# Two-layer transformer block: rope tables made on chip, both pre-norms folded into weights, masks written first, score steps interleaved, a new order of steps

## The chip, the cores and the metric

The kernel runs on the 8 cores of one Trainium2 chip. Each core takes one of 8 sequences of 512 tokens and runs the same program; nothing is exchanged between cores. The metric is the device time of the slowest core in microseconds (us). Engines: PE multiplies matrices, DVE (VectorE) and ACT (ScalarE) work on elements, POOL (GpSimd) helps, SP issues transfers. PE writes into PSUM, eight banks of 128 x 512 f32; DVE and ACT read the banks, POOL cannot.

## What is computed

Cut to its core (C = 128 channels, 16 heads of 8, 4 experts, top 2):

```
x = x + retention(layernorm(x))      # layer 1
    q, k = rope(h Wq), rope(h Wk); v = h Wv
    out = (q k^T / sqrt(8) * decay[n-m], causal) v        # no softmax
    out = groupnorm_per_head(out) * gn_weight + gn_bias ; out @ Wo
x = x + ffn_block(layernorm(x))      # layer 2; z = layernorm(x)
    h = rms(z) * n1_w
    q, k = rms_per_head(h wq) * qn_w, rms_per_head(h wk) * kn_w ; v = h wv
    z = z + softmax(q k^T / sqrt(8), causal) v @ wo       # first 32 columns of the product set to 0
    xf = rms(z) * n2_w
    wts = top-2 of softmax(xf gate_w^T), renormalized
    z + wts0*E0(xf) + wts1*E1(xf) + wts2*E2(xf) + wts3*E3(xf)    # gelu and silu networks
```

## The kernel before

**Tiles.** 512 tokens are four tiles of 128 (t = 0 to 3). Everything is f32 (a f32 product stands as two PE records); scores take q and k split into a high and a low part and stacked, so that a head uses 32 rows (`stack_q`, `stack_k`, then transposed to `q_s`, `k_s` in f32r). Four heads j = 0..3 lie in the four groups of 32 rows of the array.

**The order.** One table, `TABLE`, lists steps; every engine walks it and does its share of each step, in that order, so the table is each engine's queue, and `places()` gives each step its PSUM bank: the one whose reader stands earliest in the table. A PE step first waits until that reader is done (`fill`). `filled` counts finished banks in table order. `WM n` is n matmuls over zeros into a free bank: no data depends on them.

**Layer 1.** `LN` gives the statistics of tiles 0,1 and 2,3 on DVE, POOL takes the root by a power (`lead_y`), DVE writes the normalized rows `nat`; `XT` transposes them on PE, ACT copies them to `cT`; `Q1 t` multiplies by Wq, Wk, Wv (128 x 384). `RP t` on DVE rotates with tables of cosines and sines (`sb_rope`, two transfers of 512 KB, decay included); `HI` (ACT) and `LO` (DVE) make the stacks, `S1 s t` transposes them, `SC t pair` makes the scores of two heads j (8 short matmuls), masked by DVE (even j) and by ACT and POOL (odd j). `RO` multiplies with v and the state, `N1`, `GV`, `GR`, `GN` are the group norm, `ON` the transpose back into `cT`, `WO1` the product with Wo.

**Between the layers.** `X1 h` on DVE adds the residual, takes the statistics, and gives two variances; POOL takes the root `h_y`; `HN` on DVE writes the twice-normalized rows, `H` transposes them on PE, ACT copies them with n1_w into `cT`; `Q2 t` multiplies by wq, wk, wv. `HV`, `HR`, `RM` are the norm per head, `HI 2`, `LO 2`, `S2` stack again.

**Layer 2.** `MX t x pair` makes the scores of tile t for the row maxima (keys 0 to t, four or two banks) and then adds -1e30 above the diagonal by a matmul `idb` x `negb`; DVE reduces each bank (`mneg`). `MT` transposes the maxima, ACT copies, `SH` (SP) sends them by a small transfer into the rows of `q_s`, so that `EX t x kp pair` gives shifted scores (keys by rows), on which ACT does the exponential and POOL the mask. `PV` multiplies with v, `OT`, `N2` divide, `AO`, `WO2` project, `Y`, `T2`, `T3` are residual and norm, `XF` the transpose. `GT`, `GX`, `RT` are the router (DVE and POOL), `G`, `U`, `L1`, `L2`, `L3`, `D3`, `U3`, `U0` the experts in chunks of tiles (0,1), (3), (2), `DA`, `DB` their last products, `OUT` the stores.

Of the kernel before, what the change touches and what calls it, by code (L numbers as in the profile page):

```python
# [40 lines left out]
FMAX = float(np.finfo(np.float32).max)  # L41
BANKS = 8
# [25 lines left out]
WM 32, CL 1, LN 0, XT 0, Q1 0, LN 1, Q1 1, XT 1, Q1 2, RP 0, RP 1, Q1 3, CL 0, HI 1 0 0  # L68
HI 1 1 0, V1 0, HI 1 0 1, LO 1 1 0, HI 1 1 1, RP 2, QT 0, LO 1 0 1, V1 1, QT 1, LO 1 0 0, LO 1 1 1, V1 2, S1 1 0
RP 3, S1 0 1, S1 0 0, HI 1 1 2, ST 0, ST 1, LO 1 1 2, S1 1 1, ST 2, HI 1 0 2, LO 1 0 2, SC 0 0, SC 0 1, S1 1 2  # L70
S1 1 3, S1 0 2, SC 1 0, SC 1 1, RO 0, SC 2 1, SC 2 0, N1 0, GV 0, S1 0 3, GR 0, RO 1, QT 2, WM 2
GN 0, N1 1, GV 1, SC 3 0, GR 1, GN 1, V1 3, SC 3 1, ON 0, RO 2, ON 1, WO1 0, WO1 1, RO 3
WM 4, X1 0, X1 1, N1 2, HN 0, HN 1, H 0, GV 2, H 1, GR 2, Q2 0, GN 2, HV 0, Q2 1
WM 5, HR 0, WQ 0, ON 2, HV 1, WQ 1, HR 1, RM 0, RM 1, HI 2 1 0, HI 2 0 0, HI 2 1 1, HI 2 0 1, LO 2 0 0
WM 10, LO 2 1 0, LO 2 0 1, WO1 2, S2 0 0, S2 1 0, LO 2 1 1, X1 2, S2 0 1, Z 0, S2 1 1, MX 0 1 0, MX 0 1 1, HN 2
MX 0 0 1, MX 1 1 1, MT 0 1, H 2, MX 1 1 0, Q2 2, SH 0 1, Q2 3, MX 0 0 0, EX 0 1 0 0, HV 2, MT 0 0, WQ 2, HR 2
RM 2, SH 0 0, EX 0 1 0 1, MX 1 0 1, WM 12, HI 2 0 2, MT 1 1, HI 2 1 2, Z 1, LO 2 0 2, LO 2 1 2, MX 1 0 0, EX 0 0 0 0, SH 1 1
EX 0 0 0 1, S2 0 3, S2 1 2, S2 1 3, MT 1 0, EX 1 1 0 0, EX 1 1 0 1, MX 3 0 1, SH 1 0, PV 0 0 0, PV 0 1 0, EX 1 0 0 0, OT 0, MX 3 0 0
EX 1 0 0 1, WM 8, MX 3 1 0, MT 3 0, PV 1 0 0, MX 3 1 1, S2 0 2, SH 3 0, EX 3 0 1 0, PV 1 1 0, N2 0, OT 1, MT 3 1, N2 1
EX 3 0 1 1, MX 2 1 0, AO 0, WM 2, EX 3 0 0 0, SH 3 1, WO2 0, Y 0, T2 0, EX 3 0 0 1, EX 3 1 0 1, MX 2 0 0, WM 5, T3 0  # L80
EX 3 1 1 1, MX 2 0 1, XF 0, PV 3 0 0, G 0, Z 2, MT 2 0, MX 2 1 1, PV 3 0 1, SH 2 0, EX 3 1 0 0, EX 3 1 1 0, U 0, MT 2 1
H1 0, EX 2 0 0 1, SH 2 1, PV 3 1 0, EX 2 0 1 1, EX 2 0 1 0, EX 2 0 0 0, GT 0, PV 3 1 1, OT 3, EX 2 1 1 0, EX 2 1 0 1, EX 2 1 0 0, EX 2 1 1 1
D3 0, L1 0, N2 3, PV 2 0 0, PV 2 0 1, PV 2 1 0, PV 2 1 1, AO 1, U0 0, GX 0, OT 2, WO2 1, N2 2, L2 0
AO 2, U3 0, Y 1, T2 1, T3 1, XF 1, WO2 2, L3 0, Y 2, T2 2, RT 0, T3 2, DA 0, U 1
GT 1, DA 1, XF 2, L1 1, G 1, GX 1, U 2, L1 2, G 2, D3 1, RT 1, L2 1, U0 1, D3 2
U3 1, H1 1, GT 2, H1 2, GX 2, U3 2, DB 0, RT 2, U0 2, L2 2, DA 3, DA 2, OUT 0, L3 1
L3 2, DB 1, OUT 1, DB 2, OUT 2
"""
ORDER = [(s.split()[0], *map(int, s.split()[1:])) for line in TABLE.strip().splitlines() for s in line.split(",") if s.strip()]
# [36 lines left out]
def ordinals():  # L126
# [8 lines left out]
    for step in ORDER:  # L135
# [41 lines left out]
def tables():  # L177
# [7 lines left out]
    loc = np.arange(T) % 128  # L185
# [1006 lines left out]
```

## Time and profile before

| | before |
|---|---|
| median of 3 runs | 117.37 us (117.19 to 117.98) |
| span of the profiled execution | 115.0 us (slowest core; 113.8 to 115.0) |
| PE busy | 103.2 us (90%), 1206 matmuls |
| DVE busy | 81.7 us (71%), 276 |
| ACT busy | 68.4 us (59%), 175 |
| POOL busy | 40.3 us (35%), 81 |
| matmuls over zeros | 80, of which 32 at the start |

The span runs from the first to the last instruction of the slowest core; the measured time of a run lies 2 to 3 us above it. Busy time counts time in which an instruction of the engine was running; PE's records overlap, so a busy PE may still take more or less work in the same time.

### The profile page before, as it was taken

To read this page: it belongs to the slowest core of one execution; us is meant where nothing else is said; L and a number is where in the kernel's file an instruction comes from. 1 tells how busy PE (TensorE), PEld (TensorE's weight loads), DVE (VectorE), ACT (ScalarE), POOL (GpSimd) and SP (SyncE) were. 2 spreads that over 40 slices of the span, in tenths; PEclk is the share of its full clock that TensorE was granted. 3 is DMA by queue.
4 is the path that set the end of the run, shared out by engine and by line. 5 is a ranking of instruction groups with operands and counts; after the bars stand their busy time and mean duration, and the time that the engine had idled before them with its cause. 6 is when DMAs were issued, how large, how long until landed. Compare 5 with 4: busy or idle time off the path is not lost.

```text
span 115.0 us, 3194 instructions; the slowest of 8 cores (113.8 to 115.0 us)
## 1 busy us (share of the span) xinstructions
PE 103.2 (90%) x1206; PEld 81.0 (70%) x1206; DVE 81.7 (71%) x276; ACT 68.4 (59%) x175; POOL 40.3 (35%) x81
## 2 busy tenths in 40 slices
PE   6956899996889599888989999999999999999991
PEld 4733487874657465557766768767888889999991
DVE  0167998768859889797589979955441348979871
ACT  4011889787269744949772567966899652255120
POOL 7726004434213051485532133570455333112100
PEclk9999999999999999999999999999999999999999
DMA  3989950000000000000000000000000000000101
GB/s 46 209 241 311 303 214 6 3 0 9 0 0 0 6 0 1 0 4 1 7 0 6 1 1 3 6 0 1 7 0 6 0 0 6 0 0 0 49 2 46
DMA packets 2078, 4.30 MB, mean 37 GB/s; under 512 B 208, under 2 KB 1296, under 8 KB 1936
## 3 DMA queue, kind: packets, MB, share of 16 engines
q1 hardware_dynamic: 1920, 3.84, 11.8%
q10 hardware_dynamic: 144, 0.26, 1.2%
q8 instruction: 10, 0.16, 0.6%
q14 instruction: 4, 0.03, 0.1%
HBM read 3.81 MB, written 0.26 MB: 35 GB/s over the span
## 4 chain that ended last, share of the span: by engine, by line
PE 65%; DVE 19%; ACT 5%; DMA 4%; issue 2%; POOL 1%; DVEq 0%
PE bank L586 15%; PE bank L529 8%; PE bank L399 8%; PE bank L550 7%; PE bank L593 6%; PE bank L502 6%; PE bank L406 4%; DMA x_in<-x_dram 4%; DVE mneg L914 4%; PE bank L462 3%; PE bank L444 2%; PE bank L624 2%; PE bank L507 2%; PE bank L510 2%; ACT p L717 2%
## 5 line engine op out<-in xcount | busy, mean ns | idle before, releaser
L914 DVE TENSOR_REDUCE mneg<-bank 128x1 f32<-128x512 f32 (+3 forms) x48 | 25.6, 594 | 5.0 <-PE bank L507 4.4
L717 ACT ACTIVATE p<-bank 128x512 f32<-128x512 f32 (+1 forms) x48 | 21.6, 532 | 5.2 <-PE bank L529 4.9
L1061 POOL TENSOR_SCALAR_AFFINE_SELECT p<-p 128x256 f32<-128x256 f32 x32 | 12.6, 408 | 24.4 <-ACT p L717 23.6
L743 ACT ACTIVATE p<-bank 128x256 f32<-128x256 f32 (+2 forms) x21 | 8.8, 433 | 10.7 <-PE bank L586 10.3
L624 PE MATMUL bank<-zeros 128*128 128x256 bf16 x80 | 12.3, 310 | 1.1 <-DVE zeros L1032 1.1
L529 PE MATMUL bank<-q_s,k_s 32*128 32x128 f32 x160 | 11.4, 282 | 0.9 <-DVE mneg L914 0.7
L529 PEld LDWEIGHTS bank<-q_s,k_s 32*128 32x128 f32 x160 | 9.3, 185 | 3.9 <-issue 3.5
L624 PEld LDWEIGHTS bank<-zeros 128*128 128x128 bf16 x80 | 8.6, 112 | 3.5 <-DVE zeros L1032 1.1
L550 PE MATMUL bank<-p,v2x 128*32 128x128 f32 x320 | 10.4, 275 | 0.0
L586 PE MATMUL bank<-p,sb_experts 128*128 128x128 f32 (+1 forms) x60 | 10.2, 312 | 0.0
L586 PE MATMUL bank<-xfT,sb_experts 128*128 128x128 f32 (+1 forms) x54 | 9.6, 316 | 0.0
L502 PE MATMUL bank<-k_s,q_s 32*128 32x128 f32 (+3 forms) x64 | 9.1, 358 | 0.5 <-DVE mneg L914 0.5
L1052 POOL TENSOR_SCALAR_AFFINE_SELECT p<-p 128x512 f32<-128x512 f32 x8 | 5.0, 640 | 12.7 <-ACT p L678 12.7
L550 PEld LDWEIGHTS bank<-p,v2x 128*32 128x32 f32 x320 | 8.2, 110 | 0.8 <-ACT p L717 0.3
L586 PEld LDWEIGHTS bank<-p,sb_experts 128*128 128x128 f32 x60 | 8.4, 191 | 0.4
L593 PE MATMUL bank<-sb_experts,p 128*128 128x96 f32 x64 | 8.1, 275 | 0.1
L586 PEld LDWEIGHTS bank<-xfT,sb_experts 128*128 128x128 f32 x54 | 7.5, 192 | 0.6 <-issue 0.2
L593 PEld LDWEIGHTS bank<-sb_experts,p 128*128 128x128 f32 x64 | 7.7, 192 | 0.3 <-ACT p L743 0.2
L502 PEld LDWEIGHTS bank<-k_s,q_s 32*128 32x128 f32 x64 | 4.9, 183 | 3.3 <-issue 2.9
L399 PE MATMUL bank<-sb_first,nat 128*128 128x128 f32 x20 | 4.9, 293 | 2.5 <-DVE nat L801 1.2
L399 PE MATMUL bank<-sb_first,stack_q 128*128 128x128 f32 x32 | 4.9, 280 | 2.1 <-DVE stack_q L824 2.1
L1084 POOL TENSOR_TENSOR gl<-euler,gl 128x4 f32<-128x4 f32 (+1 forms) x3 | 3.7, 1228 | 8.7 <-DVE gl L961 8.7
(142 smaller groups left out, 193.0 us busy)
## 6 DMA issues: line engine op xcount, KB each, us to landing
sb_experts<-experts_dram SPq DMA_DIRECT2D x1, 1600.0 KB, 14.1
sb_rope<-rope_dram SPq DMA_DIRECT2D x2, 512.0 KB, 8.8
sb_third<-third_dram SPq DMA_DIRECT2D x1, 322.0 KB, 9.9
sb_second<-second_dram SPq DMA_DIRECT2D x1, 258.5 KB, 8.2
sb_first<-first_dram ACTq DMA_DIRECT2D x1, 256.0 KB, 4.2
x_in<-x_dram SPq DMA_DIRECT2D x2, 128.0 KB, 4.4
q_s<-mT SPq DMA_DIRECT2D x8, 4.0 KB
out_dram<-x_in SPq DMA_DIRECT2D x1, 128.0 KB, 3.2
```

Source lines behind the costliest of these rows:

```text
L399: last = P.transpose(dst[:, tile(i)], src, ident)
L502: P.matmul(out, qks[0][rows, 2 * x + a, tile(t)], qks[1][rows, 2 * x + a, 0:n], start=h == 1 or a == 0, stop=False, skip_group_check=True)
L529: last = P.matmul(dst[b][:, at:at + 128], qks[1][rows, 2 * x + a, tile(k)], qks[0][rows, 2 * x + a, tile(t)], start=True, stop=True, skip_ ...
L550: last = P.matmul(bank(("PO", t))[SW * j:SW * j + SW, 128 * x:128 * x + 128], v2x[:, k, at:at + SW], p2[t, x, kp][:, j, a, i, :], start=a ...
L586: last = P.matmul(dst[:, nt * m:nt * m + nt], w[weights][:, n * k + 128 * m:n * k + 128 * m + 128], src, start=k == 0, stop=k == len(sourc ...
L593: last = P.matmul(dst[:, n * CM:(n + 1) * CM], hid[:, k, tile(i)], w[f"dn{e}"][:, k * CM:(k + 1) * CM], start=k == 0, stop=k == 1, skip_gr ...
L624: P.matmul(banks[b][:, 0:TH], zeros[:, 0:128], zeros[:, 0:TH], start=True, stop=True, skip_group_check=True)
L717: A_(p2[t, x, kp][:, j].rearrange("p a k n -> p (a k n)"), src[:, 0:256 * len(keys(t, kp))], ACT.Exp, scale=float(D) ** -0.5).then_inc(S[" ...
L743: A_(hidden[c][dst][:, 0:blocks, :].rearrange("p m n -> p (m n)"), src[:, 0:128 * len(chunk(c)) * blocks], func, **affine)\
L914: V.tensor_reduce(out, scores, AX.X, ALU.max, negate=True).then_inc(S["max_read"], 1)
L1052: Q.affine_select(out=rows, in_=rows, compare_op=ALU.is_ge, fill=0.0, base=0, pattern=[[0, G], [1, 128]], channel_multiplier=-1).then_inc( ...
L1061: Q.affine_select(out=diag, in_=diag, compare_op=ALU.is_ge, fill=0.0, base=0, pattern=[[0, 2], [1, 128]], channel_multiplier=-1).then_inc( ...
```

## The change

Five things are changed together.

1. **Start.** The tables of cosines and sines (1 MB) are no longer loaded. A 48 KB load `turns` brings the decay per head and the cosines per token, and `TB t` multiplies them into `turn`: two DVE products of 128 x 256 for each of tiles 0 and 1, two POOL products for each of tiles 2 and 3. The identity, `tri` and `negb` are made by POOL; the two large clears `v1x`, `v2x` go from POOL to DVE's start. x comes in a layout with longer runs.
2. **Pre-norms folded.** `W1` multiplies (mean matrix) x (Wq Wk Wv) on PE once, so that raw x can be transposed; the factor `lead_y` is applied in `RP` and `V1`. `W2` does it for layer 2, with n1_w. `HN` and `H` are gone: `WT` gives the transposed residual stream directly, as identity x `xT` plus Wo x `cT`, and `Q2` follows from it; `h_y` is applied in `RM` and to v, and the head norm uses `h_s` (two small DVE operations more in each `X1`). `WO1` stays, as the rows are still needed.
3. **Masks first.** In `MX` the -1e30 is written first and the scores are added to it; banks are finished one matmul after the other.
4. **Interleaved scores.** Entries joined by + in the table run together on PE, one round of each in turn: three `SC` + `SC`, three `MX` + `EX`, four `EX` + `EX`. All banks of both must be free before the first matmul. `EX` has a counter `scored` of its own.
5. **Order.** The table is new; the router takes 9 small DVE operations for 15; every chunk has its own scratch; `WM` stands at the start (32) and in twelve further places (44 together, before 48 in eight).

On PE at the start, `sb_first` is Wq Wk Wv. Before:

```order
L624 MATMUL bank<-zeros 128x256 x32
L399 MATMUL bank<-sb_first,nat 128x128 x2
L406 MATMUL bank<-sb_first,cT 128x384 x2
L399 MATMUL bank<-sb_first,nat 128x128 x2
L406 MATMUL bank<-sb_first,cT 128x384 x2
```

and now:

```order
L687 MATMUL bank<-zeros 128x256 x32
L404 MATMUL bank<-sb_first,mean 128x384
L397 MATMUL bank<-ident,x_in 128x128 x4
L404 MATMUL bank<-sb_first,xT 128x384 x2
L404 MATMUL bank<-sb_third,mean 128x384
L404 MATMUL bank<-sb_first,xT 128x384 x2
```

The transposes take x itself and two products with the mean matrix are new. On DVE ahead of the first rotation (L812 before, L904 now) there stood before:

```order
L1032 MEMSET zeros 128x128
L789 BN_STATS stats<-x_in 128x6 x2
L792 BN_AGGR mv<-stats 128x2 x2
L798 TENSOR_SCALAR lead_v<-mv 128x2
L801 TENSOR_SCALAR nat<-x_in,mv,lead_y 128x128 x2
```

(and the last four rows once more), and now:

```order
L1116 MEMSET zeros 128x128
L1117 MEMSET v1x 128x2144
L1118 MEMSET v2x 128x2112
L1120 MEMSET v2x 128x4x16
L889 TENSOR_SCALAR mean<-ident 128x128
L875 BN_STATS stats<-x_in 128x6 x2
L878 BN_AGGR mv<-stats 128x2 x2
L884 TENSOR_SCALAR lead_v<-mv 128x2
L1112 TENSOR_TENSOR turn<-sb_turns 128x256 x4
```

The clears and the tables stand where the normalized rows were written. On PE between the layers, with `nat` the rows that `HN` wrote and `sb_third` the weights wq wk wv, before:

```order
L406 MATMUL bank<-sb_second,cT 128x128 x2
L399 MATMUL bank<-sb_first,nat 128x128 x2
L406 MATMUL bank<-sb_third,cT 128x384 x2
L624 MATMUL bank<-zeros 128x256 x5
L399 MATMUL bank<-sb_first,nat 128x128 x2
L624 MATMUL bank<-zeros 128x256 x10
```

and now (L506 and L508 are `WT`, L453 `SC`, L479 and L483 `RO`):

```order
L506 MATMUL bank<-xT,ident 128x128
L508 MATMUL bank<-cT,sb_second 128x128
L397 MATMUL bank<-ident,qk 128x128 x2
L404 MATMUL bank<-sb_second,cT 128x128 x2
L453 MATMUL bank<-q_s,k_s 128x128 x8
L404 MATMUL bank<-sb_third,xT 128x384
L479 MATMUL bank<-qT,state 128x128
L483 MATMUL bank<-p,v1x 32x128 x16
```

`Q2 0` now stands ahead of the last two `RO`, and no product of layer 2 waits for rows from DVE.

The diff, cut:

```diff
 TABLE = """
...
-WM 4, X1 0, X1 1, N1 2, HN 0, HN 1, H 0, GV 2, H 1, GR 2, Q2 0, GN 2, HV 0, Q2 1
...
+PV 0 1 0, OT 0, EX 3 1 0 0, N2 1, N2 0, MT 2 0, SH 2 0, EX 3 0 1 1, MX 2 1 1 + EX 3 1 1 0, PV 3 0 0, AO 0, EX 3 1 0 1, MX 2 1 0
...
+            def wt(h):
+                dst, = fill(("WT", h))
+                n = 128 * MID[h][1]
+                P.matmul(dst[:, 0:n], ident[:], xT[:, columns(MID, h)], start=True, stop=False, skip_group_check=True)
+                pe.wait_ge(S["onT_ready"], NTH["ON", h])
+                P.matmul(dst[:, 0:n], w["o1"], cT[:, columns(MID, h)], start=False, stop=True, skip_group_check=True).then_inc(filled, 1)
...
             def q2(t):
-                pe.wait_ge(S["hT_ready"], NTH["H", index(MID, t)])
-                once(loaded["third"], 16)
-                product(("Q2", t), [cT[:, tile(t)]], w["qkv2"], 3 * C)
+                once(w2_ready, 1)
+                pe.wait_ge(S["hT_ready"], NTH["WT", index(MID, t)])
+                product(("Q2", t), [xT[:, tile(t)]], w["qkv2"], 3 * C)
...
+            def maxima_begin(t, x, pair):
+                until("copied2", [NTH["S2", 1, k] for k in range(t + 1)] + [NTH["S2", 0, t]])
+                once(masks_made, 1)
+                n, units = 128 * (t + 1), [u for u in units_of(("MX", t, x, pair))]
+                dst = fill(*units)
+                for d in dst:
+                    if t >= PT:
+                        P.matmul(d[:, n - 128:n], idb[:], negb[:], start=True, stop=False, skip_group_check=True)
...
+            def maxima_and_scores(first, second):
+                dst, also = maxima_begin(*first), scores_begin(*second)
+                m = len(keys(second[0], second[2]))
+                for a in range(2):
+                    maxima_round(dst, a, *first)
+                    for r in range(m * a, m * a + m):
+                        scores_round(also, r, *second)
...
             def ln(h):
-                dve.wait_ge(x_loaded[chunk(h, LEAD)[-1] // PT], 16)
+                dve.wait_ge(x_loaded[h], 16)
                 moments(x_in, 0, chunk(h, LEAD))
                 V.tensor_scalar(lead_v[:, part(LEAD, h)], mv[:, 0, part(LEAD, h), 1], EPS_LN, None, ALU.add).then_inc(S["lead_var"], 1)
-                dve.wait_ge(S["lead_root"], NTH["LN", h])
-                for t in chunk(h, LEAD):
-                    last = V.tensor_scalar(nat[:, t, :], x_in[:, t, :], mv[:, 0, t, 0:1], lead_y[:, t:t + 1], ALU.subtract, ALU.mult)
-                last.then_inc(S["xn_ready"], 1)
...
             def rotate(t):
...
-                    V.tensor_tensor(parts(sq[:, t, :], k), parts(src[:, 0:2 * C], 1 - k), parts(sin_t[h][:, i, :], k), ALU.mult)
-                V.tensor_tensor(raw[:, t, :], src[:, 0:2 * C], cos_t[h][:, i, :], ALU.mult).then_inc(S["rope_read"], 1)
+                    V.scalar_tensor_tensor(parts(sq[:, t, :], k), parts(src[:, 0:2 * C], 1 - k), r, parts(turn[:, t, 1, :], k), ALU.mult, ALU.mult)
+                V.scalar_tensor_tensor(raw[:, t, :], src[:, 0:2 * C], r, turn[:, t, 0, :], ALU.mult, ALU.mult).then_inc(S["rope_read"], 1)
...
                 V.scalar_tensor_tensor(h_v[:, at], z_v[:, at], EPS_RMS, var, ALU.mult, ALU.add).then_inc(S["h_var"], 1)
...
+                dve.wait_ge(S["h_var"], NTH["X1", h])
+                step(V.tensor_scalar(h_d[:, at], h_v[:, at], float(D), None, ALU.mult))
+                V.reciprocal(h_s[:, at], h_d[:, at]).then_inc(S["h_scale"], 1)
...
             V.memset(zeros[:], 0.0).then_inc(zeros_made, 1)
+            V.memset(v1x[:], 0.0).then_inc(v1_cleared, 1)
+            V.memset(v2x[:], 0.0).then_inc(v2_cleared, 1)
...
+            def rope_table(t):
+                if t < PT:
+                    return
+                pool.wait_ge(loaded["turns"], 16)
+                for k, name in enumerate(("cos", "sin")):
+                    last = Q.tensor_tensor(turn[:, t, k, :].rearrange("p (h d) -> p h d", d=D), bc(w["decay"], D),
+                                           w[name][:, D * t:D * t + D].unsqueeze(1).broadcast_to([128, 2 * H, D]), ALU.mult)
+                last.then_inc(S["turn_ready1"], 1)
```

## Rows read from the trace of the kernel before

**Rows 1.** Spans and clocks of the cores: span, mean granted PE clock.

```profile
core 1: 113.8 us, clock 1.000
core 4: 115.0 us, clock 0.998
```

**Rows 2.** Windows, core 4: from:to, length, busy (instructions) of PE, PEld, DVE, ACT, POOL, granted clock, DMA share, GB/s.

```profile
0.00:12.90 12.90, 9.61 (x45) 6.04 (x45) 5.84 (x24) 2.94 (x6) 6.88 (x19) 1.00 0.85 213
12.90:40.80 27.90, 23.54 (x306) 18.44 (x304) 23.15 (x84) 21.57 (x64) 7.05 (x12) 1.00 0.11 40
40.80:77.40 36.60, 34.83 (x423) 24.28 (x426) 30.61 (x69) 24.73 (x60) 16.69 (x33) 1.00 0.01 2
77.40:111.50 34.10, 34.10 (x441) 31.48 (x432) 21.42 (x100) 18.79 (x45) 9.64 (x17) 1.00 0.02 6
```

**Rows 3.** The same windows, matmuls over zeros (L624) alone: PE, PEld, clock, DMA.

```profile
12.90:40.80 27.90, 2.96 (x21) 1.97 (x21) 1.00 0.11 40
40.80:77.40 36.60, 3.61 (x27) 2.52 (x27) 1.00 0.01 2
```

**Rows 4.** Timeline of the start: start us, us, engine line op out<-in, count, [idle before <-releaser].

```profile
0.89 0.17 DVE L1032 MEMSET zeros<- 128x128 uint32 x1 [0.89 <-PEq L1179]
1.03 1.88 POOL L1113 MEMSET v1x<- 128x2144 f32 x1
1.11 5.76 PE L624 MATMUL bank<-zeros 128*128 128x256 bf16 x32 [1.11 <-DVE zeros L1032]
5.38 0.49 DVE L789 BATCH_NORM_STATS2 stats<-x_in 128x6 f32<-128x128 f32 x2 [4.33 <-DMA x_in<-x_dram]
6.18 0.17 DVE L798 TENSOR_SCALAR lead_v<-mv 128x2 f32<-128x2 f32 x1
7.18 0.60 DVE L801 TENSOR_SCALAR nat<-x_in,mv,lead_y 128x128 f32<-128x128 f32 x2 [0.82 <-POOL lead_y L1045]
9.39 0.52 POOL L1096 MEMSET stack_q<- 128x512 f32 x1
9.48 1.05 DVE L801 TENSOR_SCALAR nat<-x_in,mv,lead_y 128x128 f32<-128x128 f32 x2 [0.81 <-POOL lead_y L1045]
10.44 0.47 DVE L812 TENSOR_TENSOR sq<-bank,sb_rope 128x128 f32<-128x128 f32 x2
10.83 0.41 DVE L813 TENSOR_TENSOR raw<-bank,sb_rope 128x256 f32<-128x256 f32 x1
```

**Rows 5.** Timeline between the layers, from the transposed group norm to `Q2`.

```profile
28.88 0.46 ACT L647 ACTIVATE cT<-bank,sb_second 128x128 f32<-128x128 f32 x1 [0.75 <-PE bank L399]
29.39 0.49 PE L406 MATMUL bank<-sb_second,cT 128*128 128x128 f32 x2 [0.32 <-ACT cT L647]
30.41 0.56 POOL L1045 TENSOR_TENSOR h_y<-h_v,mhalf 128x1 f32<-128x1 f32 x1 [2.10 <-DVE h_v L875]
33.30 1.56 PE L406 MATMUL bank<-sb_third,cT 128*128 128x384 f32 x4 [0.40 <-ACT cT L647]
```

**Rows 6.** Windows of `EX` (L529) alone: PE, PEld, clock, DMA.

```profile
40.80:77.40 36.60, 7.62 (x96) 6.01 (x96) 1.00 0.01 2
77.40:111.50 34.10, 3.82 (x64) 3.26 (x64) 1.00 0.02 6
```

**Rows 7.** Timeline of PE: two `EX` of different pairs in a row, and one alone.

```profile
54.23 0.80 PE L529 MATMUL bank<-q_s,k_s 32*128 32x128 f32 x16
64.33 0.66 PE L529 MATMUL bank<-q_s,k_s 32*128 32x128 f32 x8
```

**Rows 8.** Timeline of a `MX` of tile 3 (scores, masks, reductions).

```profile
57.96 0.73 PE L502 MATMUL bank<-k_s,q_s 32*128 32x512 f32 x4 [0.30 <-DVE mneg L914]
58.63 0.40 PE L507 MATMUL bank<-negb,idb 128*128 128x128 bf16 x4
58.90 5.64 DVE L914 TENSOR_REDUCE mneg<-bank 128x1 f32<-128x512 f32 x9 [0.48 <-PE bank L507]
```

**Rows 9.** Waits: engine line <- engine line: us in total, times, longest us.

```profile
DVE mneg L914 <- PE bank L507: 4.4, 4, 2.1
```

More of the change, by code:

```diff
@@ L78 @@
[L78 to L87, printed above, removed]
[L88 to L89 removed]
+WM 32 0, W1, XT 0, LN 0, TB 0, TB 2, XT 1, TB 1, LN 1, Q1 0, Q1 1, W2, Q1 2, CM, Q1 3, TB 3, RP 0, RP 1, HI 1 0 0, HI 1 1 0
@@ L92, in chunk @@
+ORDER = [step for entry in ENTRIES for step in entry]
 def chunk(c, groups=CHUNKS):
@@ L398, in transposed @@
                 for i, src in enumerate(sources):
-                    last = P.transpose(dst[:, tile(i)], src, ident)
+                    last = P.transpose(dst[:, tile(i)], src, ident[:])
                 last.then_inc(filled, 1)
@@ new lines, in maxima_round @@
+            def maxima_round(dst, a, t, x, pair):
+                n = 128 * (t + 1)
+                for j in range(2):
+                    rows = slice(SW * (2 * pair + j), SW * (2 * pair + j) + SW)
+                    out = dst[2 * a + j][:, 0:n] if t >= PT else dst[j][:, n * a:n * a + n]
+                    last = P.matmul(out, qks[0][rows, 2 * x + a, tile(t)], qks[1][rows, 2 * x + a, 0:n],
+                                    start=False, stop=True, skip_group_check=True)
+                    if t >= PT or a == 1:
+                        last.then_inc(filled, 1)
@@ new lines, in scores_begin, with scores_round @@
+            def scores_begin(t, x, kp, pair):
+                pe.wait_ge(shift_ready[t][x], 16)
+                return fill(*(("EX", t, x, kp, 2 * pair + j) for j in range(2)))
+            def scores_round(dst, r, t, x, kp, pair):
+                ks = keys(t, kp)
+                a, i = divmod(r, len(ks))
+                for j in range(2):
+                    rows = slice(SW * (2 * pair + j), SW * (2 * pair + j) + SW)
+                    last = P.matmul(dst[j][:, tile(r)], qks[1][rows, 2 * x + a, tile(ks[i])], qks[0][rows, 2 * x + a, tile(t)],
+                                    start=True, stop=True, skip_group_check=True)
+                    if r == 2 * len(ks) - 1:
+                        last.then_inc(scored, 1)
@@ L634, in _ @@
                       "U3": layer("U3", "u3", lambda c: [hidden[c]["h3a"][:, 0, :]], ("d3_ready", "D3")),
-                      "L3": layer("L3", "l3", blocks_of("l2"), ("l2_ready", "L2")), "DA": down_first, "DB": down_last})
+                      "L3": layer("L3", "l3", blocks_of("l2"), ("l2_ready", "L2")), "DA": down_first, "DB": down_last}
+            for step, *second in ENTRIES:
+                if second:
+                    together(step, second[0])
+                elif step[0] in work:
+                    work[step[0]](*step[1:])
         @block.scalar
@@ new lines, in heads_root @@
+            def heads_root(h):
+                act.wait_ge(S["h_scale"], NTH["X1", index(MID, chunk(h, SECOND)[-1])])
+                act.wait_ge(S["heads_sum"], h + 1)
+                at = part(SECOND, h)
+                for t in chunk(h, SECOND):
+                    last = A_(heads_l[:, t, :], heads_s[:, t, :], ACT.Ln, scale=h_s[:, t:t + 1], bias=eps[:, 1:2])
+                last.then_inc(S["heads_log"], 1)
+                act.wait_ge(S["heads_log"], h + 1)
+                A_(flat(heads_y[:, at]), flat(heads_l[:, at]), ACT.Exp, scale=-0.5).then_inc(S["heads_root"], 1)
@@ L1137, in _ @@
                 sp.dma_start(x_in[:, PT * h:PT * h + PT, :], x_v[:, PT * h:PT * h + PT, :]).then_inc(x_loaded[h], 16)
-            load("rope0")
-            for name in ("second", "rope1", "third", "experts"):
+            for name in ("turns", "second", "third", "experts"):
                 load(name)
```

399 lines of the change are left out of this document (210 added, 189 removed), and 2 rows, old and new, of the table READ.

## The prediction

> **What bounds the kernel now.** Start with the cores: the slowest spans 115.0 us, the fastest 113.8, at full clock [rows 1]. Then the windows of the slowest core, cut at three marks: the first transposes of layer 1 (12.9 us), the first maxima scores of layer 2 (40.8) and the last (77.4) [rows 2]. The reader is to see that PE carries the kernel, with a different slack in each stretch. From 77.4 to 111.5 it is busy all the time. From 40.8 to 77.4 it is busy 34.8 of 36.6 us, from 12.9 to 40.8 only 23.5 of 27.9. The matmuls over zeros are inside these figures, and the same windows for that line alone give 3.0 and 3.6 us [rows 3]. Call idle time and zeros together slack: 27.9 - 23.5 + 3.0 = 7.3 us in layer 1, 36.6 - 34.8 + 3.6 = 5.4 us in the maxima stage, none after it. What is left is work of PE: 20.6 + 31.2 + 34.1 = 85.9 us. The kernel can gain in three ways: the 12.9 us of the start, the 12.7 us of slack, and the work itself.
>
> Why PE waits is in two other views. In the timeline of the start the chain is x landing at 5.38, variance at 6.35, POOL's root, normalized rows, transposes, and the first rotation at 10.44 [rows 4]. Between the layers the timeline shows 33.30 - 29.34 = 3.96 us from the end of a `cT` copy to the first `Q2` on it, through the product with Wo, DVE's statistics, POOL's root, rows, a transpose and a copy [rows 5]. In the maxima stage the waits name DVE behind the masks: 4.4 us in four waits [rows 9].
>
> **The start.** The DVE part of the chain changes. DVE now clears `v1x` and `v2x` first. POOL took 1.88 us for the first; DVE's own clear of 128 words took 0.17, which scaled by length would be 2.85 us for 2144 words. I take 2.2 us each, between the two and nearer the POOL row, since a fixed part of the short row does not grow. So DVE is free at 1.06 + 4.4 = 5.5 us (4.8 to 6.8). x lands at 5.38 here, so this core loses next to nothing by it, but a core whose x lands earlier no longer profits. Then come the mean matrix (0.3), statistics (5.38 to 6.35, 1.0), four table products at the 0.41 us of the 128 x 256 row (1.6), statistics again (1.0) and the scaled mean matrix (0.3): the first rotation at 9.7 us, against 10.44 [rows 4]. Its three operations read two inputs as before and cost the same. PE is not in the way: the zeros end at 6.87 as before, `W1`, the transposes and `Q1 0` follow within 2.5 us. But POOL makes its own table products meanwhile, and the two neighbouring rows show the price of company: the same two L801 operations took 0.60 us, and 1.05 beside a POOL clear. At that ratio the table products take 2.9 us instead of 1.6, and with the long clears the rotation starts at 12.3. Ends: 9.0 and 12.3; I take 10.4, no gain, as some of the overlap is certain. The Trainium skill, VectorE: DVE Perf Modes, section Zero memsets can be issued as uint32 (trn2), has a memset take one cycle per element whatever the type; at the 0.96 GHz of that page 2144 elements are 2.2 us, which speaks against moving them to DVE, and the sum by it would be the same.
>
> **Between the layers.** `HN` and `H` go: four transposes, and 3.96 us of latency per chunk. In their place `WT` runs two products per tile. Its identity half does not wait for anything late; the other half (at most the 0.49 us of the 128 x 128 product) and a copy (at most 0.46) leave about 1.1 us with hand-offs. So a chunk gets to `Q2` up to 2.9 us sooner. PE pays: eight products at about 0.26 us in series (two of 384 columns took 1.56) are 2.1 us, less about 0.6 for the four transposes, +1.5 us of work. Not all latency is on the path: DVE and ACT are busy 23.2 and 21.6 of 27.9 us in this stretch [rows 2, 5], and the two operations more in `X1` and the split head norm cost DVE about what `HN` gave back. I take 1.8 us off the slack of this stretch (7.3 to 5.5); ends 0 and 2.9.
>
> **Masks first.** Work is the same. Before, the first bank of a `MX` of tile 3 was ready only after four score matmuls and a mask: the scores start at 57.96, the reduction at 58.90 [rows 8]. Now the four masks (0.40) and the first score matmul come first and the bank is ready after some 0.7 instead of 0.9 us. Over four waits, half of them on the path: -0.4 us; ends 0 and -0.9 (0.2 in each of the four waits plus the end of the stage) [rows 9].
>
> **Interleaved scores.** `EX` keeps PE 7.6 + 3.8 us [rows 6]. One step of 8 matmuls alone takes 0.66 us, two in a row on different row groups 0.80 together: they overlap already where the order puts them side by side [rows 7]. A `MX` of 0.7 us with an `EX` inside should cost about 0.25 us more than the `MX`, so three such save about 0.4 each, 1.2. Of four `EX` + `EX`, most replace neighbours that overlapped already; 0.1 each. `SC` + `SC` likewise, taken as nothing. Together -1.6 us; ends -0.4 (only the latter) and -3.0 (all seven save the 0.5 of an isolated step).
>
> **Zeros, router, loads.** 48 zeros behind the start took 6.6 us, 0.137 each [rows 3]; 44 are 6.0. They lie in waits, and are counted as slack. The shorter router lies beside a PE that has no idle time from 77.4 on, and DVE is busy only 21.4 of 34.1 us there [rows 2]: nothing, unless the last weights come late. The large load is gone, and no PE wait names one after the start: nothing.
>
> **Sum.** Start 0; work +1.5 - 1.6 = -0.1; slack -1.8 and -0.4. That is -2.3 us, span 112.7. The profiled execution lies 2.4 us under the median of the runs, which I keep: **117.4 - 2.3 = 115.1 us**.
>
> **Rivals.** *DVE takes over (117.0).* In the maxima stage DVE is busy 30.6 us beside 31.2 of PE work [rows 2]; the new order also puts the last `X1` behind the first `MX`. If the reductions and what stands between them set the stage, the 1.6 of interleaving and the head start end in waits for DVE, and only the 0.4 of masks first is left. For it: 5.64 us of nine reductions without a gap [rows 8]. Against: DVE had 6 us of idle time there.
>
> *Banks (slower, 119.5).* A joint entry starts only when four or six of the eight banks are free, and the later reader decides. PE then stands, or runs behind, at seven places in layer 2. Should each wait one reduction longer (5.64 us for nine, 0.63 each), that is 4.4 us: 115.1 + 4.4 = 119.5. It decides from 0.33 us per entry. For it: PE already waited 0.30 us for one reduction [rows 8]. Against: the `PV` steps put a microsecond of other work in between.
>
> *Company on the port (117.0).* The rotation starts at 12.3 instead of 10.4, +1.9 us, as DVE and POOL multiply the tables at the same time: 115.1 + 1.9 = 117.0 [rows 4]. The Trainium skill, SBUF — State Buffer, section Who interferes with whom, says that a DVE instruction with two SBUF inputs contends with a GpSimd one that reads SBUF, and that the one that comes second is blocked until the other ends; that is this rival.
>
> *Everything comes (112.6).* The start at 9.0 and the whole 2.9 between the layers: 115.1 - 1.4 - 1.1.
>
> *The clock (119).* The granted clock is 1.00 in every window now [rows 2]. The zeros are placed elsewhere; if 4 us of work ran at the lower level, 1.2 instead of 2.4 GHz, that is about +4.
>
> **How the numbers follow.** Chances: forecast 0.48 (113.8 to 116.4), DVE takes over 0.20, port 0.10, everything 0.10, banks 0.08, clock 0.04. The range 113.0 to 118.0 holds the forecast, both cases at 117.0 with their spread, and part of the best one; banks, clock and the rest of the best case stay out, under 0.2. A measurement of this kernel can tell about 1% from no change. Faster by over 1% (below 116.2): most of the forecast, the best case, and a little of the two at 117.0, 0.60. Within 1%: 0.28. Slower: 0.12.
>
> **What would show it.** The first rotation near 10.4 us, with DVE free at 5.5; table products near 0.41 us each (far more: the port). About 1 us from the `cT` copy to `Q2`, and the first maxima scores near 39 us. A `MX` + `EX` entry within 1.0 us on PE, no wait of PE above 0.3 us ahead of joint entries. A maxima stage of 35 to 36.5 us with PE slack near 5; if DVE is busy for more than 90% of it, the first rival holds. The last stretch without idle time of PE and a span near 112.7. The forecast is wrong if the first maxima scores are not ahead of 40.8, or if the gain up to there is gone again by the last.

## The result, and the profile after

The changed kernel takes 115.58 us (115.49 to 115.68, four runs), the kernel before 117.53 beside it (117.19 to 117.98): a ratio of 0.984, 95% interval 0.981 to 0.988. Runs in which one die as a whole was slowed by a lower clock, or whose time lay over 1.5% above the fastest of the same kernel, stand in no median or ratio here; the others are called comparable. In the profiled execution the slowest core spans 113.8 us, where it spanned 115.0 before and 112.7 were forecast: the span gave 1.2 of the 2.3 us. The median core is at 112.7 (114.3 before), but the forecast was for the slowest:

```profile
core 0: 113.8 us, clock 0.985
core 4: 112.6 us, clock 1.000
core 5: 113.2 us, clock 0.998
```

So the profile has to be read on two cores: core 4, which nothing disturbs, for what the change does to the work, and core 0 for what sets the time. Windows of core 4 after, cut at the same marks as [rows 2] (columns as there), and then an early core of before, core 1, so that like stands against like:

```profile
0.00:12.70 12.70, 9.86 (x48) 6.29 (x48) 10.71 (x30) 3.96 (x9) 7.36 (x25) 1.00 0.77 206
12.70:36.50 23.80, 21.84 (x290) 17.11 (x291) 20.54 (x73) 20.84 (x60) 8.28 (x14) 1.00 0.01 3
36.50:73.00 36.50, 35.08 (x426) 24.33 (x426) 30.91 (x75) 24.59 (x61) 11.81 (x26) 1.00 0.01 3
73.00:109.90 36.90, 36.81 (x455) 32.90 (x453) 20.42 (x89) 19.97 (x49) 13.28 (x22) 1.00 0.02 6
```

```profile
0.00:11.90 11.90, 9.73 (x46) 6.26 (x46) 6.03 (x25) 3.11 (x7) 6.88 (x19) 1.00 0.83 223
11.90:39.60 27.70, 23.36 (x305) 18.30 (x303) 22.93 (x83) 21.43 (x64) 7.03 (x12) 1.00 0.14 44
39.60:76.10 36.50, 34.73 (x421) 24.18 (x424) 30.52 (x69) 24.76 (x60) 16.70 (x33) 1.00 0.01 2
76.10:111.30 35.20, 35.15 (x451) 32.30 (x439) 21.83 (x101) 19.19 (x46) 9.64 (x17) 1.00 0.02 6
```

The zeros alone in core 4 after (line L687; before, [rows 3]):

```profile
12.70:36.50 23.80, 2.18 (x14) 1.42 (x14) 1.00 0.01 3
36.50:73.00 36.50, 4.63 (x30) 2.52 (x30) 1.00 0.01 3
```

The reader is to see: the start is 0.8 us longer, layer 1 is 3.9 shorter, the maxima stage has the same length, and the last window is 1.7 longer, with 1.7 us more work of PE in it and less in the two before: the new order moved work behind the last maxima. What stands behind the windows is 0.2 longer. Together an early core spans 112.6 us where it spanned 113.8. With zeros and idle time as slack: layer 1 has 23.8 - 21.84 + 2.18 = 4.1 us (before 7.3), the maxima stage 36.5 - 35.08 + 4.63 = 6.1 (5.4). Work is 19.7 + 30.5 + 36.8 = 86.9 us where it was 20.4 + 31.1 + 35.2 = 86.7. All of the gain is slack of layer 1 (3.2 us); the start, the slack of the maxima stage, the work and the end give 2.0 of it back.

**The start,** timeline of core 4:

```profile
1.45 1.84 DVE L1117 MEMSET v1x<- 128x2144 f32 x1 [0.40 <-issue]
3.68 1.82 DVE L1118 MEMSET v2x<- 128x2112 f32 x1 [0.39 <-issue]
6.56 1.87 DVE L1112 TENSOR_TENSOR turn<-sb_turns 128x256 f32<-128x256 f32 x4
7.52 1.39 POOL L1187 TENSOR_TENSOR turn<-sb_turns 128x256 f32<-128x256 f32 x2
9.43 0.60 DVE L904 SCALAR_TENSOR_TENSOR sq<-bank,lead_y,turn 128x128 f32<-128x128 f32 x2
10.22 1.39 POOL L1187 TENSOR_TENSOR turn<-sb_turns 128x256 f32<-128x256 f32 x2
10.46 0.67 DVE L907 TENSOR_TENSOR qk<-raw,sq 128x256 f32<-128x256 f32 x1
12.07 0.42 DVE L907 TENSOR_TENSOR qk<-raw,sq 128x256 f32<-128x256 f32 x1
12.76 0.66 PE L397 MATMUL bank<-ident,stack_q 128*128 128x128 f32 x4 [0.98 <-DVE stack_q L916]
```

The clears end at 5.50 us, as the prediction had it. The four table products of L1112 one by one, as least, median and greatest duration in ns, with the starts of the first and the last:

```profile
L1112 DVE TENSOR_TENSOR turn<-sb_turns x4: 415/418/864, 6.6 to 7.6; 128x256 f32<-128x256 f32 x4
```

Three take 0.42 us; the one that starts at 7.6, beside POOL's first product (from 7.52), takes 0.86. The first rotation comes at 9.43, earlier than the 10.4 forecast, but the first transposes of stacks come at 12.76: two rotations, two sums and a stack fill the time between. The early core of before (core 1) had both sooner; its statistics began when x had landed, at 4.19 us, where the clears now hold DVE until 5.50:

```profile
9.25 0.47 DVE L812 TENSOR_TENSOR sq<-bank,sb_rope 128x128 f32<-128x128 f32 x2
11.96 0.66 PE L399 MATMUL bank<-sb_first,stack_k 128*128 128x128 f32 x4
```

**Between the layers,** core 4:

```profile
24.13 0.45 ACT L715 ACTIVATE cT<-bank,sb_second 128x128 f32<-128x128 f32 x1
24.68 0.44 PE L508 MATMUL bank<-cT,sb_second 128*128 128x128 f32 x2
25.45 0.28 ACT L715 ACTIVATE xT<-bank 128x128 f32<-128x128 f32 x1
26.31 0.91 PE L404 MATMUL bank<-sb_third,xT 128*128 128x384 f32 x2
27.02 0.56 POOL L1133 TENSOR_TENSOR h_y<-h_v,mhalf 128x1 f32<-128x1 f32 x1 [0.64 <-DVE h_v L967]
```

From the copy (24.58) to `Q2` are 1.73 us where there were 3.96 [rows 5], with a score step of `SC` in between; the root ends at 27.58, more than a microsecond after `Q2` has begun.

**The clock.** Timeline of PE, core 0, and then core 4:

```profile
12.75 0.66 PE L397 MATMUL bank<-ident,stack_q 128*128 128x128 f32 x4 [0.98 <-DVE stack_q L916]
14.78 1.07 PE L453 MATMUL bank<-q_s,k_s 32*128 32x128 f32 x16 [0.82 <-ACT v1x L723]
18.82 1.08 PE L483 MATMUL bank<-p,v1x 128*32 128x128 f32 x32
```

```profile
14.78 0.67 PE L453 MATMUL bank<-q_s,k_s 32*128 32x128 f32 x16 [0.83 <-ACT v1x L723]
17.63 1.08 PE L483 MATMUL bank<-p,v1x 128*32 128x128 f32 x32
```

Both cores stand idle for 0.98 and 0.82 us ahead of 12.75 and 14.78. In core 0 the clock then falls to its lower level, 1.2 of 2.4 GHz, and stays there for 3.4 us (windows of core 0; the PEclk column is the sixth behind the length):

```profile
14.00:16.00 2.00, 1.22 (x17) 1.14 (x18) 1.97 (x8) 1.33 (x6) 0.00 (x0) 0.72 0.00 0
16.00:18.00 2.00, 2.00 (x10) 2.00 (x11) 1.93 (x7) 1.48 (x3) 1.23 (x2) 0.50 0.00 0
```

It is 1.2 us behind core 4 at 18.82 (`RO`, against 17.63) and ends 1.2 us later. In the eight comparable runs of this kernel, 14 of 64 cores show 0.985 and a span of 113.6 to 113.9, and each run has at least one. In the 36 comparable runs of the kernel before that ran beside the experiments, every core is at 0.996 or above but in one run (0.982).

### The profile page after: what moved, and what is told of

Read it like the earlier page. It is cut to its first block, busy times and chain, and to the rows that moved or that the text cites. A ratio compares the mean times of both kernels' runs of the same rounds, so it can differ in the third digit from the quotient of the medians.

```text
span 113.8 us, 3224 instructions; the slowest of 8 cores (112.6 to 113.8 us)
## 1 busy us (share of the span) xinstructions
PE 105.3 (93%) x1214; PEld 82.4 (72%) x1214; DVE 83.3 (73%) x265; ACT 69.4 (61%) x177; POOL 40.6 (36%) x87
## 4 chain that ended last, share of the span: by engine, by line
PE 66%; DVE 26%; issue 4%; ACT 2%; DVEq 0%
PE bank L649 14%; PE bank L613 9%; PE bank L397 9%; DVE mneg L1006 8%; PE bank L560 7%; PE bank L404 6%; PE bank L535 4%; PE bank L656 4%; PE bank L453 3%; DVE x_in L1083 2%; PE bank L687 2%; PE bank L483 2%; DVE v1x L1117 2%; DVE v2x L1118 2%; DVE turn L1112 2%
## 5 line engine op out<-in xcount | busy, mean ns | idle before, releaser
L687 PE MATMUL bank<-zeros 128*128 128x256 bf16 x76 | 12.2, 305 | 1.9 <-DVE zeros L1116 1.1
L687 PEld LDWEIGHTS bank<-zeros 128*128 128x128 bf16 x76 | 7.9, 110 | 5.3 <-DVE mneg L1006 2.0
L613 PE MATMUL bank<-p,v2x 128*32 128x128 f32 x320 | 11.0, 276 | 0.0
L397 PE MATMUL bank<-ident,stack_q 128*128 128x128 f32 x32 | 5.5, 300 | 1.0 <-DVE stack_q L916 1.0
L749 ACT ACTIVATE q_s<-bank 128x512 fp32r<-128x512 f32 x8 | 4.8, 594 | 2.5 <-PE bank L397 2.5
```

Source lines behind the costliest of these rows:

```text
L397: last = P.transpose(dst[:, tile(i)], src, ident[:])
L613: last = P.matmul(bank(("PO", t))[SW * j:SW * j + SW, 128 * x:128 * x + 128], v2x[:, k, at:at + SW], p2[t, x, kp][:, j, a, i, :], start=a ...
L687: P.matmul(banks[b][:, 0:TH], zeros[:, 0:128], zeros[:, 0:TH], start=True, stop=True, skip_group_check=True)
```

## The experiments

All ran beside the kernel before on the same chip, and the ratios are to it. "Early core" is one whose first transposes of stacks come near 12.76 us or sooner with no fall of the clock, "late core" one that has them at 13.34. The unchanged kernel again:

> The changed kernel once more, beside which the others of this call are read. Every theory: 0.984 of the kernel before, 115.5 us, one or more cores with a granted clock near 0.985 and a span near 113.8, the others near 112.6.

115.49 us, ratio 0.985 (0.983 to 0.988). Early cores span 112.6 us, late ones 113.2, those with the fall 113.7. That is the scale for all that follows.

**1. Zeros in the two idle pieces of the start.**

```diff
-HI 1 1 1, S1 0 0, RP 2
+HI 1 1 1, WM 8 13, S1 0 0, RP 2
-QT 0, RP 3, SC 0 0 + SC 0 1
+QT 0, RP 3, WM 6 14, SC 0 0 + SC 0 1
```

> Eight zeros ahead of the first transposes of layer 1 (PE idle 0.98 us there) and six ahead of the first joint scores (idle 0.82 us). Theory clock: the slowest core is slow because its granted clock falls at about 15 us, right behind these two idle stretches; with work in them no core falls, all span 112.6 to 112.9 and the time goes down by 1.0 us, to 114.5 (0.975 of before). Rival: the fall has nothing to do with these gaps, or the zeros only delay real work: same time as the changed kernel or up to 0.3 us more, with cores still at 0.985.

115.29 us, 0.983 (0.981 to 0.986). Of 48 cores none is below 0.995: the fall is gone, so it hangs on these idle pieces. But the slowest core of a run is still at 113.2 to 113.8 us. In the profiled execution it is a late one; two early ones lose 0.6 us behind the last maximum, for a reason that I did not follow. The 0.2 us are within the intervals.

**2. Joint entries one after the other.**

```diff
 def together(first, second):
+    for step in (first, second):
+        {"SC": retained_scores, "MX": maxima, "EX": scores}[step[0]](*step[1:])
+    return
```

> The ten joint entries run one step after the other, same order, same banks, same waits otherwise. Theory of the prediction: interleaving saves 1.6 us of PE work, so this is 1.0 to 1.6 us slower than the changed kernel (116.5 to 117.1). Rival (PE overlaps neighbours on different row groups by itself, and DVE hides the rest): within 0.3 us of the changed kernel.

115.47 us, 0.984 (0.982 to 0.987); early cores span 112.6 as before. Interleaving brings nothing to the time. The timelines of PE say why; first `MX 2 1 1 + EX 3 1 1 0` interleaved (core 4 of the changed kernel), then in sequence (core 4 of this one):

```profile
69.19 0.38 PE L523 MATMUL bank<-negb,idb 128*128 128x128 bf16 x4
69.51 0.44 PE L535 MATMUL bank<-k_s,q_s 32*128 32x384 f32 x2
69.52 0.55 PE L560 MATMUL bank<-q_s,k_s 32*128 32x128 f32 x5
69.79 0.33 PE L535 MATMUL bank<-k_s,q_s 32*128 32x384 f32 x2
69.79 0.38 PE L560 MATMUL bank<-q_s,k_s 32*128 32x128 f32 x3
```

```profile
69.79 0.38 PE L523 MATMUL bank<-negb,idb 128*128 128x128 bf16 x4
70.11 0.44 PE L535 MATMUL bank<-k_s,q_s 32*128 32x384 f32 x2
70.12 0.44 PE L560 MATMUL bank<-q_s,k_s 32*128 32x128 f32 x4
70.39 0.33 PE L535 MATMUL bank<-k_s,q_s 32*128 32x384 f32 x2
70.40 0.38 PE L560 MATMUL bank<-q_s,k_s 32*128 32x128 f32 x4
```

In sequence the first `EX` matmul still starts 0.01 us after the first of `MX`: they use different groups of 32 rows. The interleaved pair ends 0.98 us after its first mask, the sequence 0.99. The Trainium skill, TensorE: Matmul & The Clock Gate, section The mechanism, has PE pull a weight load for rows not in use ahead of matmuls in flight, so that such tiles overlap. The trace agrees: in sequence the weight loads of `EX` start at 70.12 us, while the first matmuls of `MX` run from 70.11 to 70.55.

**3. Masks last again.**

```diff
 dst = fill(*units)
-for d in dst:
-    if t >= PT:
-        P.matmul(d[:, n - 128:n], idb[:], negb[:], start=True, stop=False, skip_group_check=True)
...
 maxima_round(dst, a, t, x, pair)
+maxima_masks(dst, t)
...
+        last = P.matmul(d[:, n - 128:n], idb[:], negb[:], start=False, stop=True, skip_group_check=True)
+    last.then_inc(filled, 1)
```

> Only the masks go back behind the scores in each maxima step; joint entries stay joint and get their masks at the end. Theory of the prediction: 0.4 us slower than the changed kernel (115.9), at most 0.9. Rival: DVE is behind anyway by the time a bank is ready, no difference (within 0.2 us).

117.14 us, 0.999 (0.997 to 1.002), in seven of thirteen runs; five others took 119.4 to 120.9 and one 127.7. Early cores that keep their clock span 112.8 us, so the time between masks and reductions is worth 0.2. The other 1.5 go with the clock: the slowest core of each of the seven runs is at 0.968 to 0.985, core 7 of the profiled one for 6.8 us from 46.8, with a span of 115.4.

**4. Masks first alone, in the kernel before.** The same exchange, the other way, in the old order; the banks of a step are also finished and reduced in the order of the changed kernel.

> The kernel before, with one part of the change alone: the masks of the maxima scores are written first and banks are finished one score matmul after the other. On undisturbed cores the part is worth 0.1 to 0.3 us in the changed kernel, and 1.5 us of the slowest core's time there, where without it single cores fall to the lower clock. Theory A (that larger worth is the clock, and the kernel before has no falls of the clock): within 0.4 us of the kernel before. Theory B (the part itself shortens the maxima stage): 1 to 1.6 us faster than the kernel before.

120.4 us, 1.026 (1.024 to 1.028): slower, which neither theory had. Core 0 spans 118.3 us at a clock of 0.957, core 7 114.2 at 1.000. The timeline of PE in core 0:

```profile
46.81 0.27 PE L517 MATMUL bank<-sb_first,mneg 128*8 128x128 f32 x1 [0.62 <-DVE mneg L914]
47.70 0.50 PE L509 MATMUL bank<-k_s,q_s 32*128 32x256 f32 x4
48.13 2.69 PE L624 MATMUL bank<-zeros 128*128 128x256 bf16 x12
```

The kernel before (core 1) had 0.37 us of idle time ahead of this transpose, and its twelve zeros took 1.47. Here it is 0.62, the clock falls while the zeros run, and they take 2.69. A core that keeps the clock is 0.3 us longer than its like of before (114.2 against 113.9, first transposes at 12.05 and 12.07). The rest of the 3 us goes with two falls in core 0, at 48.2 and 72.1. So masks first is worth between +0.3 and -0.2 us by itself, and -1.5 or +3 by the clock, with the sign set by the order around it. Which of the shifted waits loses the clock is not isolated: the kernel before stood idle for 0.74 us ahead of 50.90 and kept it.

**5. The root on the path again.**

```diff
 pe.wait_ge(S["hT_ready"], NTH["WT", index(MID, t)])
+pe.wait_ge(S["h_root"], NTH["X1", index(MID, t)])
```

> The changed kernel in which the second layer's projections (Q2) also wait for the root of each tile's variance, as a pre-norm that has to be ready ahead of the projection would. No arithmetic changes. Theory A (the fold pays by taking the root's chain off the path between the layers): the first maxima scores start 1 to 2 us later than the 37.5 us of the changed kernel, and the time is 0.8 to 2 us longer, 116.3 to 117.5 us. Theory B (the gain between the layers comes from the order of the work, and the root is ready by the time Q2 is reached): within 0.3 us of the changed kernel's 115.5 us.

120.42 us, 1.029 (1.026 to 1.032), far more than either theory gave.

```profile
28.42 0.88 PE L404 MATMUL bank<-sb_third,xT 128*128 128x384 f32 x2 [1.45 <-POOL h_y L1134]
```

On late cores (13.34) without a fall the first reduction of a maximum moves from 37.87 to 40.03 us and the span from 113.2 to 116.5: 3.3 us, of which 2.2 stand in layer 1 and 1.1 in the maxima stage. The slowest cores add one or two falls (0.967; 118.6 us). So the gain needs the root off the path. It is not the size of the fold by itself: in an order written for it, the wait also holds up `RO` behind `Q2`, and no run has the fold in the old order, or the new order without it.

**6. The clear of `v2x` on POOL,** behind the products of tile 3.

> The changed kernel in which the clear of v2x and its ones are made on POOL after the fourth rotation's products, in place of VectorE's 1.82 us before the first rotation. The theory that VectorE's clears bound the start: VectorE is free 2.2 us earlier, the first rotation comes with its raw tile and table, at 8.6 to 9.0 us where it was 9.42, and the time falls by 0.3 to 0.7 us. The rival (the first tile's matmuls, which are released by x and by the column product, bound the start; or the clear on POOL slows VectorE's later work at the port): within 0.2 us, or up to 0.5 us slower.

115.8 us, 0.989 (0.985 to 0.992): no gain. Rotations start at 8.9 to 10.0 us. In five of the eight cores the table products now wait for the landing of the turns and take 2.3 us, not 1.87; in the other three they take 1.87. The earliest cores gain up to 0.6 us at the first transposes, and two of eight show a fall at 14.4.

**7. All 44 later zeros out.**

> The changed kernel without its 44 later matmuls over zeros (the 32 of the start are kept). They are 6.8 us of TensorE's time. Theory A (they cost their time only where TensorE is otherwise idle and keep the granted clock): single cores show a stretch at 0.5 in the maxima stage, of 3 to 7 us as in the kernel with its masks last, and the slowest core is 1 to 4 us later, 116.5 to 119.5 us. Theory B (the clock holds without them; a part of them stands on the path, as the chain of waits has it): 0.5 to 1.5 us faster, 114 to 115 us.

119.6 to 121.2 us in three of seven runs, 1.029 (1.023 to 1.034); the other four took 121.8 to 122.8. In the profiled execution every core falls, each one to three times:

```profile
core 4: 115.5 us, clock 0.956
core 5: 118.0 us, clock 0.909
```

PE had 6.8 us less to do, and the kernel took 5 us more.

**8. Three of the twelve pieces out** (11 matmuls; PE waits 0.39 and 0.34 us for a bank ahead of two of them).

```diff
-EX 0 0 0 1, MX 1 1 1, WM 4 6
+EX 0 0 0 1, MX 1 1 1
-EX 1 0 0 0 + EX 1 0 0 1, WM 4 10, MT 3 0, SH 3 0, WM 3 11
+EX 1 0 0 0 + EX 1 0 0 1, MT 3 0, SH 3 0
```

> The changed kernel without three of its twelve pieces of zeros (11 matmuls), those that wait for VectorE to free their bank in the profile (0.34 and 0.39 us ahead of them, on the chain of waits). Theory A (they hold the clock): falls of the granted clock in the maxima stage, 0.5 to 3 us slower. Theory B (they lie on the path): 0.3 to 0.6 us faster. Third (the slack of the maxima stage takes them): within 0.2 us.

The six runs took 118.26, 120.3 and four times 128.6 to 131.7 us; only the first is comparable, and there is no interval. In it all eight cores are at 0.956 or 0.970. PE after (core 4) and here (core 0):

```profile
46.66 0.61 PE L687 MATMUL bank<-zeros 128*128 128x256 bf16 x4 [0.39 <-DVE mneg L1006]
47.35 0.43 PE L560 MATMUL bank<-q_s,k_s 32*128 32x128 f32 x4
```

```profile
47.46 0.69 PE L560 MATMUL bank<-q_s,k_s 32*128 32x128 f32 x4 [1.08 <-DVE mneg L1006]
```

`WM 4 6` fills 0.61 of a gap of 1.08 us and delays nothing: `EX` starts at 47.35 with it and, on a core that started 0.1 us later, at 47.46 without. With it out, this core has the lower clock from 47.0 for 6.8 us. In six of the eight cores the clock falls in this gap or just behind it, for 6.8 us; in the other two it falls 0.9 us behind it, for 3.4, and once more near 62 and 63 us. Each core spans 2.3 us or more above its like.

**9. Half of each long maximum** (the reductions of tiles 2 and 3 read half a row; the other half of the maxima is left out).

```diff
-out, scores = mneg[:, t, x, j, a:a + 1], src[:, 0:n]
+out, scores = mneg[:, t, x, j, a:a + 1], src[:, n - n // 2:n]
```

> The changed kernel in which the 32 reductions of the maxima of tiles 2 and 3 read only the last half of each row (192 or 256 keys in place of 384 or 512), so that VectorE has some 7 to 8 us less to do in the maxima stage; the other half of the maxima is left out. Theory A (TensorE and the chain through it set the stage, VectorE has room): within 0.4 us of the changed kernel. Theory B (VectorE sets the stage, the rival of the prediction): 1.5 to 4 us faster. Third (TensorE's waits become other ones, and the clock falls): slower.

114.7 to 115.4 us, 0.982 (0.980 to 0.984). Window of the maxima stage, core 1, an early one, up to the end of the last maxima scores, with the 426 matmuls of above:

```profile
36.50:72.70 36.20, 34.92 (x426) 24.52 (x426) 24.53 (x75) 24.60 (x61) 11.76 (x26) 1.00 0.01 3
```

DVE has 6.4 us less to do; the stage gets 0.3 shorter, and so does the span (112.3). The last reduction ends 1.1 sooner (73.70, not 74.83), but 0.8 of that is its own length. DVE does not set the stage.

**10. Products of tile 3 held back,** with the zeros of experiment 1; and the same with the clear of `v2x` on POOL.

```diff
 pool.wait_ge(loaded["turns"], 16)
+if t == 3:
+    pool.wait_ge(S["low1"], NTH["LO", 1, 1, 0])
```

> The changed kernel with 14 more matmuls over zeros ahead of the first transposes and the first scores of layer 1, and with POOL's two table products of tile 3 held back until VectorE has made the first stacks. Theory: in cores whose first transposes start at 13.34 us in place of 12.75, the products stand beside VectorE's sum L907, which takes 0.67 to 0.92 us there where it takes 0.42 alone. Held back, all cores start at 12.4 to 12.8, the slowest core's span is 112.5 to 112.9 where it was 113.2 to 113.8, and the time is 114.7 to 115.0 us. The rival (the late cores are late by their loads, or the fourth rotation then waits for its table): 115.3 us or more.

> The same, with the clear of v2x and its ones on POOL behind the held back products. In the changed kernel with this clear moved alone, the best cores rotated first at 8.9 and 9.25 us and had their first transposes at 12.2 to 12.6; others lost it to POOL beside VectorE (0.57 us for a table product where it was 0.47). Theory: with the products held back too, the first transposes come at 12.1 to 12.7 and the time is 0.1 to 0.4 us under that of the kernel with the held back products alone. The rival (the landing of the turns, 5.9 to 6.7 us, and TensorE's own work set the start; the clear on POOL delays VectorE's later sums): the same or slower.

115.5 us, 0.986 (0.983 to 0.988), and 115.9, 0.989 (0.986 to 0.992). The first half of the theory holds: L907 is back at 0.42 to 0.43 us and early cores have their first transposes at 12.51. But by the first maxima they are level again (37.31 against 37.30), as the products now stand beside the third sum (0.69 us). And late cores remain. Windows from 4 to 6 us, core 0 (early) and core 1 (late) of the first of the two:

```profile
4.00:6.00 2.00, 2.00 (x20) 1.76 (x19) 1.89 (x5) 0.00 (x0) 0.00 (x0) 1.00 0.95 145
```

```profile
4.00:6.00 2.00, 2.00 (x12) 1.34 (x11) 1.89 (x5) 0.00 (x0) 0.00 (x0) 1.00 0.92 155
```

In the same 2 us the one does 20 zeros, the other 12, which by that pace reaches the higher clock only near 6.9 us; the clock column reads 1.00 in both, so this is an inference from the zeros. Its 32 zeros end late, the first product with the mean matrix starts at 7.40 instead of 6.03, and the first transposes come 0.8 us later. No version here beats the changed kernel beyond the intervals.

## Why the prediction was right, and where it was not

The time is 0.5 us above the forecast, inside the range and on its side. Of the steps some held and one large one failed; the sum came out by offsets, and in part by luck. Of the 2.3 us forecast for the span, 1.2 came (115.0 to 113.8, and 113.8 to 112.6 on early cores); about half a microsecond more came outside the span, for which the sum had no term.

- **Start, 0.** On the profiled slowest cores the first transposes of stacks come 0.4 us sooner (13.15 before, 12.75 after), on early ones 0.8 later: 0.2 ahead of the first rotation, 0.6 behind it. The clears were sized right, 1.06 to 5.50. Three of the four table products took the 0.42 us that I had for them; the company of POOL fell on the fourth (0.86) and on the first sum L907 (0.67, up to 0.92 on other cores, for 0.42). That is some 0.7 us together, an estimate from these rows, where the rival had 1.9. A rotation, now with a scalar as a further input, took 0.13 + 0.06 us more, where I had it at the same cost.
- **Between the layers, -1.8.** Slack fell by 3.2 us, beyond my end of 2.9, and the first maxima of the slowest core came at 37.9 us, not near 39. I had kept back a third because DVE and ACT were busy; experiment 5 shows that the root alone, put back on the path of the new order, costs 2.2 us there and 1.1 more behind it. So the mechanism is at work and I gave it too little; how much of the 3.2 is the fold and how much the order is open.
- **Masks first, -0.4.** On undisturbed cores -0.2 in the new order (experiment 3) and +0.3 in the old (4). For the slowest core it is the clock, which this step did not contain. The slack of the maxima stage, from which I took these 0.4 us, rose by 0.7.
- **Interleaved scores, -1.6: the step that failed.** 0.0 (experiment 2). I took the 0.66 us of a lone `EX` as what it costs PE, and one beside another as a saving of the order [rows 7]. The `MX` + `EX` entry did cost what I had, 0.98 us for 0.7 + 0.25, but the same two steps in sequence cost 0.99. PE lets neighbours on other rows overlap by itself, in whatever entry they stand; the 0.66 of a lone step runs to the end of its last matmul, and a neighbour on other rows has started inside it.
- **Work, -0.1.** Measured +0.2, though interleaving gave nothing and the products of `WT` were added: by their lines these are 2.9 us of busy time (1.5 in L506, 1.4 in L508), where I had 2.1. What saved the difference is open; no run took it apart. Nor had I a term for work that changes its stretch: the last stretch, taken as unchanged, has 1.7 us more of it.
- **Around the span.** I kept 2.4 us between profile and run. Run by run it is 2.1 to 2.3 before and 1.8 after, so some 0.45 of the 1.7 us gained on this chip (117.2 to 115.5) lies outside the span. Both kernels with the clear of `v2x` back on POOL have 2.1; what it is was not tried, so this part of the gain has no cause shown.
- **Rivals.** DVE is busy 85% of the maxima stage, below the mark of 90, and experiment 9 settles it. Banks: PE stands idle ahead of no joint entry of layer 2 in core 4 (the 0.83 us ahead of the first one of layer 1 end with ACT's work on `v1x`), and without joint waits (experiment 2) the time is the same. The clock had 0.04 of the chances and the wrong form: I thought of 4 us of work at the lower level everywhere. In the changed kernel it takes single cores for 3.4 us, and since the slowest of eight counts, 14 cores of 64 are enough to put every run 1.1 us above its early cores and 0.5 above its late ones. It is why the slowest span was 113.8 and the median core's 112.7.
- **Zeros, 0.** The 44 took 6.8 us, not 6.0. As time on PE the step stands where it was looked at: `WM 4 6` delays nothing (experiment 8), and 14 more zeros leave the first transposes at 12.76 (experiment 1). As a cover they are worth 5 us (experiment 7), which the step did not contain.

## What to carry to other kernels

Price a step on PE by the distance between the starts of its neighbours, not by the duration of one step alone: here PE overlapped matmuls on different rows without being told. Where a kernel holds the clock with work over zeros, each wait on PE has two prices, its own length and the fall that it may cause on some core; look at every core's clock after each edit, and refill the gaps before judging it. Price a latency on a serial chain in the order in which it will stand: once the order behind it was written anew, putting the root's wait back cost 3.3 us of span, more than either theory had. And follow each stretch to the end of the span: 3.1 us won up to the first maxima were 1.2 at the end.

## What the runs showed of the hardware that was not expected

- Falls of the clock came with idle pieces of PE of about a microsecond: with 0.98 and 0.82 us idle at the start 14 of 64 cores were at 0.985, with both filled (experiments 1 and 10) one of 144. Where four zeros had covered a gap of 1.08 us, and seven more were gone later, all eight cores of the one comparable run fell.
- Identical programs on one chip differ core by core by when the higher clock comes at the start, 3.8 to 7.0 us as worked out from the pace of the zeros: the cores that get it last finish the zeros late and have their first transposes of stacks 0.6 to 0.8 us later.
- A clear of 2144 f32 words on DVE shows as 1.84 us with 0.40 of "issue" ahead of it; clear after clear follows at 2.23 us. The Trainium skill, VectorE: DVE Perf Modes, section Zero memsets can be issued as uint32 (trn2), has one cycle per element, which at the 0.96 GHz of that page makes an estimate of 2.2 us: by the distance of the starts the trace agrees, by the row's duration alone it would not.
- DVE's operations on two SBUF tensors took 0.42 us alone; beside POOL's product the sum L907 took 0.50, 0.67 or 0.92 and a table product 0.86, while L904 and L905, which read a bank, kept their 0.60 and 0.47. The Trainium skill, SBUF — State Buffer, section Who interferes with whom, has a DVE instruction with two SBUF inputs contend with a GpSimd one that reads SBUF; the trace agrees.
